# A two-layer metaformer on eight cores: distances by a sign mask, a later xb, and a rearranged end of mixture 1

**Trace summary.** The page is one execution under the profiler, slowest core; times in us unless marked ns, Lnnn a source line. Parts: engine busy times, 40 slices in busy tenths (PEclk is TensorE's granted clock), DMA queues, the critical chain, the costliest instruction groups (busy, mean ns, idle before and its releaser), DMA issues.

```text
span 86.4 us, 1683 instructions; the slowest of 8 cores (85.9 to 86.4 us)
## 1 busy us (share of the span) xinstructions
PE 77.9 (90%) x546; PEld 63.7 (74%) x546; DVE 60.6 (70%) x171; ACT 59.7 (69%) x140; POOL 52.1 (60%) x60
## 2 busy tenths in 40 slices
PE   5987958989999999999999999789999799999950
PEld 2334535453899989999999743539999699999940
DVE  1252589857887736669988836638885899989790
ACT  4215895793799999999699023635999984976800
POOL 1030020658968897999986095693039999994300
PEclk9999999999999999999999999999999999999999
DMA  0329999989999999999999960600000292000001
GB/s 6 127 55 292 230 336 309 281 334 301 245 298 290 282 336 290 353 345 339 354 305 309 349 263 19 226 17 8 0 0 4 25 249 101 0 0 0 0 0 61
DMA packets 4920, 15.86 MB, mean 183 GB/s; under 512 B 552, under 2 KB 1200, under 8 KB 4912
## 3 DMA queue, kind: packets, MB, share of 16 engines
q1 hardware_dynamic: 3040, 9.58, 35.0%
q0 software_dynamic: 1584, 5.77, 23.0%
q10 hardware_dynamic: 288, 0.41, 1.6%
HBM read 15.62 MB, written 0.14 MB: 182 GB/s over the span
## 4 chain that ended last, share of the span: by engine, by line
PE 62%; DVE 13%; POOL 7%; issue 6%; ACT 5%; DMA 3%; DVEq 0%; POOLq 0%; ACTq 0%
PE pY L446 8%; PE pY L448 7%; PE pY L447 7%; PE pH L446 7%; PE pH L447 7%; PE pH L448 7%; DMA xt_in<-in_xt 3%; POOL wl L955 3%; PE pH L338 3%; POOL rstd L965 2%; DVE hl L897 2%; PE pB L526 2%; DVE xn L730 1%; POOL wh L960 1%; PE pH L478 1%
## 5 line engine op out<-in xcount | busy, mean ns | idle before, releaser
L955 POOL TENSOR_TENSOR wl<-raw,wh 128x512 fp32r<-128x512 f32 x27 | 34.2, 1289 | 12.0 <-DVE comb L885 4.8
L652 ACT ACTIVATE pH<-pH,par 128x256 f32<-128x256 f32 x60 | 24.0, 450 | 4.8 <-PE pH L448 3.2
L897 DVE TENSOR_TENSOR hl<-pH,hh 128x512 fp32r<-128x512 f32 x30 | 20.4, 690 | 6.8 <-ACT hh L661 5.0
L446 PE MATMUL pY<-hh,wh 128*128 128x256 f32 x64 | 18.7, 292 | 0.7 <-DVE hl L897 0.7
L338 PE MATMUL pH<-idle 128*128 128x512 bf16 x64 | 18.1, 419 | 0.9 <-DVE idle L934 0.9
L448 PE MATMUL pY<-hl,wh 128*128 128x256 f32 x64 | 18.0, 281 | 0.0
L447 PE MATMUL pY<-hh,wl 128*128 128x256 f32 x64 | 17.9, 279 | 0.0
L446 PE MATMUL pH<-xh,wh 128*128 128x256 f32 x56 | 16.0, 285 | 0.0
L447 PE MATMUL pH<-xh,wl 128*128 128x256 f32 x56 | 15.8, 282 | 0.0
L448 PE MATMUL pH<-xl,wh 128*128 128x256 f32 x56 | 15.8, 282 | 0.0
L661 ACT ACTIVATE hh<-pH 128x512 fp32r<-128x512 f32 x20 | 12.0, 598 | 1.7
(11 more groups left out here) (209 smaller groups left out, 110.6 us busy)
## 6 DMA issues: line engine op xcount, KB each, us to landing
raw<-in_weights SPq DMA_DIRECT2D x16, 512.0 KB, 8.7
wh<-in_weights POOLq DMA_DIRECT2D x11, 512.0 KB, 15.4
cb<-comb_rows SPq DMA_DIRECT2D x2, 384.0 KB, 4.9
par<-in_params ACTq DMA_DIRECT2D x1, 249.5 KB, 6.4
par<-in_params ACTq DMA_DIRECT2D x1, 152.0 KB, 3.1
xt_in<-in_xt SPq DMA_DIRECT2D x1, 128.0 KB, 2.9
x_c<-in_x SPq DMA_DIRECT2D x1, 128.0 KB, 6.6
out<-x_moe SPq DMA_DIRECT2D x1, 128.0 KB, 1.7
```

The source lines that it names most:

```text
L446: mm(bank, hi, mh, start=first, stop=False)
L652: last = fn(one, one, ACT.Gelu, bias=col(f"b1_{n}")[:, t:t + 1])
L897: tt(ring(hl, K), unit, ring(hh, K).bitcast(F32), ALU.subtract).then_inc(lo_done, 1)
L955: tt(w_rows(wl, i), raw_rows(i), w_rows(wh, i).bitcast(F32), ALU.subtract).then_inc(w_lo["pool"], 1)
```

**Starting point.**

| what | before |
|---|---|
| time, median of 3 | 89.24 us |
| profiled execution, its own time | 88.26 us |
| its span on the slowest core | 86.4 us (cores 85.9 to 86.4) |
| TensorE busy | 77.9 us, 90% |
| VectorE busy | 60.6 us, 70% |
| ScalarE busy | 59.7 us, 69% |
| GpSimd busy | 52.1 us, 60% |
| granted TensorE clock | 0.993 to 1.0 on all cores |
| chain that ended last | TensorE 62%, VectorE 13%, GpSimd 7%, issue 6%, ScalarE 5%, DMA 3% |

**Task.**

```python
x = x + deformable_attention(ln_c(x))      # q = Wq x; offsets = 4 tanh(W2 gelu(w1 q + b1)) on a 4 x 4 grid
                                           # kv = Wkv grid_sample_bilinear(q, grid + offsets)
                                           # softmax(q k / 4) v, then Wout and b_out
t = tokens(x)                              # 256 tokens x 128 channels
t = t + sum_e comb[:, e] * (gelu(ln(t) @ w1[e].T + b1[e]) @ w2[e].T + b2[e])     # mixture 1, top 2 of 8
x = from_tokens(t)
# channel attention: d = max and e = mean of ln_c(x) over the pixels
y = softmax(d d^T + e e^T); x = x + alpha * (y d) + beta * (y e)
t = tokens(x); t = t + mixture_2(ln(t)); x = from_tokens(t)
```

**Modification.** It does five things. The absolute value of two of the three planes of `dist` is taken by clearing the sign bit, and these two planes are clamped in an operation of their own, ahead of the wait for the third. GpSimd adds `xb` after the samples are done. The rounding of the gate weights moves on VectorE from before the key mask to after the second copy of `attT`. In mixture 1 the last expert's output is weighted in two operations, one per token tile, each with its own semaphore, and the sum `x_moe[0]` is made on GpSimd behind the root of norm 2. In the channel attention the mean row comes from a product of `per_pixel` with `xn` instead of from `de`, the matmuls that bring `x_moe[0]` into the third token tiles come behind the transpose of the maximum, and `keep_clock` there has four matmuls, not six.

```diff
-KEEP = dict(..., outer=6, first=1, q=1)
+KEEP = dict(..., outer=4, first=1, q=1)
@@ TensorE, channels()
-                pe.wait_ge(prod_done, E)
-                for t in range(TT):
+                for t in range(TT):
+                    pe.wait_ge(*((last0_done, 1), (prod_done, E))[t])
                     mm(x2t[t], tile(prod[:, (E - 1) % 2], t), ident, start=False, stop=True).then_inc(x2t_mm, 1)
-
-                pe.wait_ge(moe_done, 1)
-                for t in range(TT):
-                    mm(x3t[t], tile(x_moe[0], t), ident, start=True, stop=False)
                 keep_clock(KEEP["norm"])
...
-                pe.wait_ge(mean_done, 1)
-                transpose(pH[2][:, 0:P], de[:, 1:2].to_broadcast([P, P]), ident).then_inc(mean_row_mm, 1)
+                for t in range(TT):
+                    last = mm(pH[2][:, 0:P], per_pixel[:].to_broadcast([P, P]), xn[:, t], start=t == 0, stop=t == TT - 1)
+                last.then_inc(mean_row_mm, 1)
                 pe.wait_ge(max_done, 1)
                 transpose(pA[:, 0:P], de[:, 0:1].to_broadcast([P, P]), ident).then_inc(max_mm, 1)
+                pe.wait_ge(moe_done, 1)
+                for t in range(TT):
+                    mm(x3t[t], tile(x_moe[0], t), ident, start=True, stop=False)
                 keep_clock(KEEP["outer"])
@@ VectorE, attention()
-                link(stt(dist[:, 1:], dist[:, 1:], -1.0, dist[:, 1:], ALU.mult, ALU.max))
+                link(ts(dist[:, 1:].bitcast(U32), dist[:, 1:].bitcast(U32), 0x7FFFFFFF, None, ALU.bitwise_and))
+                ts(near[:, 1:], dist[:, 1:], 1.0, 1.0, ALU.min, ALU.subtract)
 
                 dve.wait_ge(dist_done, 1)
-                link(ts(near[:], dist[:], 1.0, 1.0, ALU.min, ALU.subtract))
+                link(ts(near[:, 0], dist[:, 0], 1.0, 1.0, ALU.min, ALU.subtract))
                 tt(smp[:], spread(near[:, 0], 1, 2), near[:, 1:3], ALU.mult).then_inc(smp_done, 1)
...
                 weights_lo(LO_PIECES["kv"])
-                dve.wait_ge(par_in, 16)
-                gates = ...
-                link(nc.vector.tensor_copy(gate_parts[:, :, 0], gates))
-                tt(gate_parts[:, :, 1], gates, gate_parts[:, :, 0].bitcast(F32), ALU.subtract).then_inc(dve_const, 1)
                 dve.wait_ge(kv_mm, 1)
...
                 nc.vector.tensor_copy(tile(attT, 1), pH[0][:, 0:P]).then_inc(attT1_sb, 1)
+                dve.wait_ge(par_in, 16)
+                gates = ...
+                link(nc.vector.tensor_copy(gate_parts[:, :, 0], gates))
+                tt(gate_parts[:, :, 1], gates, gate_parts[:, :, 0].bitcast(F32), ALU.subtract).then_inc(dve_const, 1)
 
                 statistics(1, x1t)
@@ VectorE, experts(n)
-                weigh(E - 1)
-                dve.wait_ge(acc_most, n + 1)
-                dve.wait_ge(prod_done, (n + 1) * E)
-                tt(x_moe[n][:], acc[:], prod[:, (E - 1) % 2], ALU.add).then_inc(moe_done, 1)
+                if n == 0:
+                    dve.wait_ge(y_mm, LAST_OF[E - 1] + 1)
+                    for t in range(TT):
+                        stt(tile(prod[:, 1], t), tile(pY[1], t), col("b2_0")[:, E - 1:E], tile(cb[:, E - 1], t),
+                            ALU.add, ALU.mult).then_inc((last0_done, prod_done)[t], 1)
+                else:
+                    weigh(E - 1)
+                    dve.wait_ge(acc_most, n + 1)
+                    dve.wait_ge(prod_done, (n + 1) * E)
+                    tt(x_moe[1][:], acc[:], prod[:, (E - 1) % 2], ALU.add).then_inc(moe_done, 1)
@@ GpSimd
             pool.wait_ge(par_in, 16)
+            pool.wait_ge(smp_done, 1)
             tt(xb[:], x_c[:], col("b_out").to_broadcast([P, PIX]), ALU.add).then_inc(xb_done, 1)
...
             root(2)
+            pool.wait_ge(acc_most, 1)
+            pool.wait_ge(prod_done, E)
+            tt(x_moe[0][:], acc[:], prod[:, (E - 1) % 2], ALU.add).then_inc(moe_done, 1)
             weights_lo(POOL_LO["norm2"])
```

More of the change, by code:

```diff
@@ L76 @@
 POOL_LO_WINDOW = ((3, 2, 2, 2, 2, 0), (3, 2, 2, 2, 0, 0))
-KEEP = dict(start=12, offsets=7, samples=4, kv=1, softmax=7, norm=7, input=2, outer=6, first=1, q=1)
+KEEP = dict(start=12, offsets=7, samples=4, kv=1, softmax=7, norm=7, input=2, outer=4, first=1, q=1)
 LEAD = 4
@@ L256, in metaformer @@
         y_mm, prod_done, acc_done = sem("y_mm"), sem("prod_done"), sem("acc_done")
-        acc_most, moe_done = sem("acc_most"), sem("moe_done")
+        acc_most, last0_done, moe_done = sem("acc_most"), sem("last0_done"), sem("moe_done")
         group, ident = col("group"), col("ident")
@@ L770, in attention @@
                 weights_lo(LO_PIECES["kv"])
-                dve.wait_ge(par_in, 16)
-                gates = par[:, COL["gate0"][0]:COL["gate1"][1]].rearrange("p (l e) -> p l e", l=2)
-                link(nc.vector.tensor_copy(gate_parts[:, :, 0], gates))
-                tt(gate_parts[:, :, 1], gates, gate_parts[:, :, 0].bitcast(F32), ALU.subtract).then_inc(dve_const, 1)
                 dve.wait_ge(kv_mm, 1)
@@ L797, in attention @@
                 nc.vector.tensor_copy(tile(attT, 1), pH[0][:, 0:P]).then_inc(attT1_sb, 1)
+                dve.wait_ge(par_in, 16)
+                gates = par[:, COL["gate0"][0]:COL["gate1"][1]].rearrange("p (l e) -> p l e", l=2)
+                link(nc.vector.tensor_copy(gate_parts[:, :, 0], gates))
+                tt(gate_parts[:, :, 1], gates, gate_parts[:, :, 0].bitcast(F32), ALU.subtract).then_inc(dve_const, 1)
                 statistics(1, x1t)
```

**Outcome.** Faster: a run takes 0.8% less time than it did.

The kernel after takes 88.31 us (median of 7, 87.97 to 88.51), beside 88.98 us for the kernel before in the same comparison (median of 7, 88.83 to 89.27): ratio 0.992, 95% interval 0.9896 to 0.9944, a gain of 0.67 us where 0.48 was forecast. A later comparison on another chip gave 0.9955 (0.9937 to 0.9972), 87.8 beside 88.25 us. Ratios count fast executions alone: of the kernels under "Experiments", one execution at 89.97 us and one at 93.55 us had cores of one die at a lower clock and are left out of them.

A forecast was written before the change was run, and what follows sets the result against it. Where the change acts, nothing was held bound by throughput: single small operations hand over between engines, each moving the end. 0.34 + 0.04 + 0.1 = 0.48 us, 89.24 to 88.76; predicted 88.75 us, range 88.35 to 89.15.

The forecast's parts named there:

- The distances: Before mixture 1: faster absolute value and split clamp start VectorE's product near 10.65 in place of 10.99, 0.34 us gained.
- the forecast's own way to the other side: `xb` beside VectorE's split behind the samples delays the mask about 0.4; GpSimd's later splits stretch channel scores 0.3: 89.5 us.
- The gate parts: Before the key masks: taking them out gives 0.04 us more at most; behind the attention copy they fit an idle stretch.
- The end of mixture 1: Between the mixtures: expert 7's first half is there after about 0.28 us, so TensorE goes straight on, 0.1 us gained.
- The mean row and the moved tiles: Between the mixtures: the chain did not wait for them, so no term in the sum.
- the sum moved to GpSimd: Between the mixtures: GpSimd takes over about 0.74 us, with 1.59 us of idle ahead of `wde`, so it costs nothing.

**Why the prediction missed, and what it had right.**

The forecast was 88.75 us, 0.48 less than 89.24, in a range from 88.35 to 89.15; the kernel took 88.31, beside 88.98 for the kernel before in the full comparison. The direction was right, the time fell 0.04 us under the range. The step that failed is the sum: it had terms for the places that the change touches and put mixture 2, whose work the change leaves as it was, at nothing without a reason. The largest part of the gain came there: 0.37 us on cores without a disturbance.

**The main cause: a pause in mixture 2 that went away.** In the kernel before, VectorE paused 0.41 us between a satisfied wait and its cast, on every core. The pause hangs on the place of the cast in VectorE's list of operations and waits: as the 188th record it pauses, as the 186th or 189th it does not. The change took two records away ahead of it. One idle memset added to the kernel before gave the same 0.37 us in the trace and a ratio of 0.9965 (0.9951 to 0.9979). Two added to the kernel after brought the pause back (0.9974, 0.9959 to 0.9989), and three took it away again (0.9946, 0.9925 to 0.9967). What the chip does at that place is not shown. With the pause back, the change was worth 0.23 us (0.10 to 0.36), less than half of the 0.48 forecast. That the whole gain came near the forecast is luck: terms that were too large and a loss that had no term met a gain that had none.

**The distances, 0.34 us, were mis-sized, by a wait that the forecast left out.** It took the absolute value's 0.72 us from the one profiled core, where it overlapped GpSimd's sum of `xb`. It named that overlap ("perhaps") and yet counted all of it. On seven of the eight cores before, the product came 1.87 us after the tanh, and after the change it comes 1.74 after it, 0.13 us less. There the chain does not run through the absolute value (0.42 us before, 0.29 after): the last clamp waits for ScalarE's third plane and starts 1.48 us after the tanh in both kernels. What gained is that this last clamp has one plane in place of three, 0.22 us in place of 0.36; the faster absolute value at most makes room for the other two planes ahead of it, which no run shows alone. The durations forecast for the new operations, 0.29, 0.29 and about 0.2, were measured as 0.29, 0.29 and 0.22. The Trainium skill ("VectorE: DVE Perf Modes", section "Mode 2×_2P — use both read ports for one tensor") states that an operation with one tensor input in SBUF can take two results a cycle and one with two tensors cannot; the trace agrees, with 0.29 against 0.42 us for 256 columns.

**The collisions with `xb`** are the rest of that term: while GpSimd adds `xb`, a VectorE operation that starts beside it takes longer (0.80 us in place of 0.42). They took 0.07 to 0.38 us on four of eight cores before and none in the first profile after. With the late `xb` put alone into the kernel before, the stretch from the tanh to the key mask was even on all cores (4.66 or 4.67 us), but the ratio was 0.9988 (0.9961 to 1.0014). So their worth at the slowest core is not settled. Nor is the collision gone: on one core of the kernel after with three memsets, `xb` met the split of weights behind the samples and cost 0.4 us, the forecast's own way to the other side.

**The gate parts**, moved away from before the key mask, were put at 0.04 us at most and gave 0.03; from the key mask to the first copy of mixture 1 their new place costs 0.01 us or nothing (7.47 or 7.48 before, 7.48 or 7.49 after).

**The end of mixture 1, 0.1 us, was worth 0.02.** The forecast put the first half of the last expert's product at about 0.28 us and let TensorE go on sooner with it. A half took 0.35 us, but that was not what held TensorE: it was still busy with the four passes over the accumulator's tiles, before as after. At the full clock its addition starts 0.22 us after the second half of these passes does in both kernels, and so 0.34 us earlier where the product starts 0.35 earlier.

**The mean row and the moved tiles "were not what the chain waited for".** True before of the mean row, but the product that replaced it is longer: it ends at 51.78 on the core compared, where the old transpose, shifted with the rest, would have ended at 51.63 (52.00 less 0.37), and now the channel scores wait for the mean part. That cost 0.11 us on every core, where the forecast had nothing. With the transpose put back alone, and the tiles left in their new place, the stretch from the statistics to the scores was 4.04 us again in place of 4.15, and the ratio was 0.9919 (0.9896 to 0.9942) beside 0.9955 (0.9937 to 0.9972) for the full change on the same chip. That difference of 0.3 us is more than the stretch explains.

**That the sum moved to GpSimd costs nothing** held: of 1.59 us of idle time ahead of its first split behind the channel weights 1.02 were left.

The parts measured in the traces are 0.13, 0.03, 0.02, -0.11 and 0.37, together 0.44 us; from the tanh to the output an undisturbed core gained 0.42 (75.03 to 74.61). On the second chip the gain was 0.40 (0.9955 of 88.25). On the first it was 0.67, and the 0.2 us between them are not explained. The collisions, which vary from execution to execution, can be a part of it. The lower clock on cores 4 to 7, which all executions after showed on the first chip and none on the second, goes the other way: it made mixture 1 0.6 to 0.7 us longer on these cores. Whether the kernel before ran at that clock too in the first comparison is not on record; its 88.98 us there, beside 88.25 and 88.28 on two other chips, would fit. And part of the miss in microseconds is plain: the forecast subtracted from 89.24, the median of three, where seven gave 88.98. From 88.98 its 0.48 gives 88.50, inside its range.

**What to carry to other kernels.**

Read a duration on all cores before it goes into a sum: the slowest core's row may hold a collision that the others do not have, and without it another wait may end last. After a change, compare the stretches that it does not touch as well; where one of them moved, shift the instruction list by an idle instruction or two in both kernels before the gain is put down to the change. A step that is moved off a wait can become the wait itself: give its own length, not only its slack.

**What the runs showed of the hardware that was not expected.**

An idle VectorE let 0.41 us pass between a satisfied wait and the next instruction when that instruction was the 188th record (operations and waits) of its list, and 0.04 us when it was the 186th or the 189th, without exception on the eight cores of each of the eight traces. The collision on the way to the samples depends on who starts first: GpSimd's sum took 0.61 us and VectorE's product 0.80 when GpSimd was first, and 1.09 and 0.69 (the split of weights) when VectorE was. Removing a pause can lay bare a transfer: the landing of the spread shares, 8.8 us after them, left three of the sixteen cores in the two traces of the kernel after about 0.5 us behind the others in this stretch, and with the pause, in the kernel before, a landing after 8.7 us left its core no later than the rest.
